# A graph max-aggregation kernel: mask quarters to ScalarE, transposed permutation to VectorE, last step reordered

## The edit

From graph 3 on ScalarE makes all four mask quarters (two before and two after it normalises graph n-2), where VectorE made quarters 0 and 1. VectorE makes the transposed permutation of all graphs with one comparison per tile, after the late tiles of the graph before are reduced and freed (in step 0 after the permutation); the two-pass form on ScalarE and its `distance` buffer go. In the last step VectorE finishes graph 6 (both merges and the layer norm) before it reduces the first rows of graph 7, and the last graph's tiles are gathered in the order 0, 1, 2, 5, 6, 7, 3, 4 and turned in five groups in place of four.

```diff
-LAST = [[0], [1, 2, 3], [5, 6, 7], [4]]
+LAST = [[0], [1, 2], [5, 6, 7], [3], [4]]
+LAST_ORDER = [0, 1, 2, 5, 6, 7, 3, 4]
 GATHER_ORDER = [0, 1, 2, 3, 5, 6, 7, 4]
...
 def scalar_mask(n):
-    return [[], [0, 1, 2, 3], [2, 3], [2, 3]][n] if n < 4 else [2, 3]
+    return [[], [0, 1, 2, 3], [2, 3]][n] if n < 3 else [2, 3, 0, 1]
...
             gathers(0, 0)
             gathers(1, 1)
-            with pool.Fori(1, B // 2) as pair:
+            with pool.Fori(1, B // 2 - 1) as pair:
                 gathers(2 * pair, 0)
                 gathers(2 * pair + 1, 1)
+            gathers(B - 2, 0)
+            gathers(B - 1, 1, LAST_ORDER)
...
-            def transpose_perm(n, side, tiles):
-
-                act.wait_ge(s_row, n + 1)
-                wait(act, s_turned, 2 * (n - 1))
-                for t in tiles:
-
-                    wait(act, s_permt, T * n + t - 1)
-                    nc.scalar.activation(distance[:, t % 2, :], rank_row[:, side, :],
-                                         ACT.Abs, bias=cst[:, CONST["minus_node"][0] + t:CONST["minus_node"][0] + t + 1]
-                                         ).then_inc(s_distance, 1)
-                    act.wait_ge(s_distance, T * n + t + 1)
-                    nc.scalar.activation(perm_t[:, side, t, :], distance[:, t % 2, :],
-                                         ACT.Relu, bias=1.0, scale=-1.0).then_inc(s_permt, 1)
...
                 if n + 3 < B:
-                    make_mask(n + 3)
+                    make_mask(n + 3, [2, 3])
                 if n >= 2:
                     for h in range(2):
                         normalise(n - 2, h)
+                if n + 3 < B:
+                    make_mask(n + 3, [0, 1])
                 if not late:
-                    transpose_perm(n, side, range(T))
                     copy_ranks(n + 2, side)
...
                     reduce_tiles(step, n - 1, 1 - side, LATE)
                     finish_agg(step, n - 1, 1 - side)
                     free_rows(step, LATE)
+                    transpose_perm(n, side)
...
-                    reduce_head(step, n, side)
+                        reduce_head(step, n, side)
                 if not late:
                     make_perm(step, n + 2)
-                if n + 3 < B:
-                    make_mask(n + 3)
-                if late:
+                if first:
                     transpose_perm(n, side)
                 if not first:
                     merge_first_rows(n - 1, 0)
-                reduce_tiles(step, n, side, EARLY[0])
-                free_rows(step, EARLY[0])
+                if not last:
+                    reduce_tiles(step, n, side, EARLY[0])
+                    free_rows(step, EARLY[0])
                 if not first:
                     merge_first_rows(n - 1, 1)
                     for h in range(2):
                         layer_norm(step, n - 1, h)
+                if last:
+                    reduce_head(step, n, side)
...
-                reduce_tiles(step, B - 1, 1, [t for t in tiles if t > 2])
+                reduce_tiles(step, B - 1, 1, [t for t in tiles if t > 0])
```

More of the change, by code:

```diff
@@ L215, in gnn_kernel @@
         low = sb("low", [P, B], F32)
-        distance = sb("distance", [P, 2, N], F16)
         n_above = sb("n_above", [P, 2, CLS], F32)
@@ L299, in gnn_kernel @@
         s_permt = sem("perm_t_made")
-        s_permt_late = sem("perm_t_of_the_last_two_made")
-        s_distance = sem("distance_made")
         s_turned = sem("agg_turned")
@@ L392, in spare, with gathers @@
                             gather(sp_rows[:, k % SPARE, :], sp_index[:, k:k + 1], s_sprows)
-            def gathers(n, side):
+            def gathers(n, side, order=GATHER_ORDER):
                 first = isinstance(n, int) and n == 0
@@ L397, in gathers @@
                 spare(n)
-                for t in GATHER_ORDER:
+                for t in order:
                     if not isinstance(n, int) or n > 0:
@@ L511, in turn_agg @@
                     if h == 0:
[L513 to L516, removed]
+                        pe.wait_ge(s_permt, n + 1)
                         wait(pe, s_aggt, 2 * n - 1)
@@ L634, in copy_ranks @@
                 act.wait_ge(s_row_ps, n + 1)
-                wait(act, s_permt, T * (n - 1))
+                wait(act, s_permt, n - 1)
                 for h in range(2):
@@ L1047, in transpose_perm @@
                 v.wait_ge(s_row, n + 1)
-                v.wait_ge(s_turned, 2 * (n - 1))
+                wait(v, s_turned, 2 * (n - 1))
                 for t in range(T):
@@ L1051, in transpose_perm @@
                                           const_of("node")[:, t:t + 1], None, ALU.is_equal)
-                ins.then_inc(s_permt_late, 1)
+                ins.then_inc(s_permt, 1)
             def reduce_head(step, n, side):
```

## The program it belongs to

```python
mask = A != 0
pri = -jnp.arange(N)                                  # N = 1024, S = 25
vals, idx = jax.lax.top_k(jnp.where(mask, pri, -inf), S)
feats = jnp.where((vals > -inf)[..., None], x[idx], -inf)
agg = feats.max(axis=2)
agg = jnp.where((mask.sum(-1) <= S)[..., None], jnp.maximum(agg, 0.0), agg)
h = jnp.concatenate([x, agg], axis=-1)
out = layernorm(x + relu(h @ W + b))
```

## Baseline

| | us |
|---|---|
| time before, median of 3 runs (393.38 to 394.35) | 393.65 |
| time of the profiled execution | 395.52 |
| its span in the trace | 393.3 |
| VectorE busy | 298.5 (76%) |
| TensorE busy | 271.4 (69%) |
| GpSimd busy | 262.9 (67%) |
| ScalarE busy | 236.4 (60%) |
| share of the chain that ended last: DVE / PE / POOL | 53% / 20% / 9% |

### Profiler output for the unedited kernel

How to read it: one execution, slowest core, us unless ns; L and a number is a source line. 1 busy time by engine, 2 the same in 40 slices (tenths; PEclk the granted TensorE clock), 3 DMA queues, 4 the chain that set the end, 5 groups by cost and what they waited for, 6 DMA issues and landing times.

```text
span 393.3 us, 7398 instructions
## 1 busy us (share of the span) xinstructions
PE 271.4 (69%) x2610; PEld 180.5 (46%) x2632; DVE 298.5 (76%) x1014; ACT 236.4 (60%) x296; POOL 262.9 (67%) x256
## 2 busy tenths in 40 slices
PE   0477491498569884997399819991998464916991
PEld 0256381386228551774177506850574242404540
DVE  3486998998898789968996889698778975087515
ACT  1398099999991799968985999449823002200402
POOL 2005787787787778777787778787777877777100
PEclk9999596589869896999599968997799958865597
DMA  7997649764828265828573431443134215422401
GB/s 296 411 403 286 179 154 348 274 199 148 271 55 307 51 245 171 301 63 238 184 258 104 107 95 42 109 122 81 48 108 138 57 48 153 108 53 53 122 2 53
DMA packets 34922, 63.38 MB, mean 161 GB/s; under 512 B 4929, under 2 KB 21569, under 8 KB 34882
## 3 DMA queue, kind: packets, MB, share of 16 engines
q1 hardware_dynamic: 19138, 42.87, 30.9%
q0 software_dynamic: 7680, 15.74, 15.6%
q10 hardware_dynamic: 8064, 4.27, 3.6%
HBM read 58.66 MB, written 4.19 MB: 160 GB/s over the span
## 4 chain that ended last, share of the span: by engine, by line
DVE 53%; PE 20%; POOL 9%; issue 8%; ACT 4%; DMA 4%; DVEq 1%; SPq 0%; POOLq 0%; another core or an unknown queue 0%
POOL rows L379 9%; DVE perm L942 5%; DVE agg L786 5%; PE bank L503 5%; PE bank L504 5%; PE bank L530 4%; DVE mask L883 4%; DVE tops L962 3%; DMA raw<-in_adj_t 3%; PE bank L553 2%; DVE high L904 2%; DVE rest L1146 2%; DVE lowest L1152 2%; DVE near L794 2%; DVE agg_t L1185 2%
## 5 line engine op out<-in xcount | busy, mean ns | idle before, releaser
L379 POOL DMA_INDIRECT rows<-in_table,index x240 | 260.9, 1087 | 102.0 <-issue 85.3
L530 PE MATMUL bank<-perm_t,agg 128*128 128x512 bf16 x122 | 51.9, 425 | 41.4 <-DVE rank L937 40.4
L503 PE MATMUL bank<-bits,perm 128*128 128x128 bf16 x512 | 58.8, 220 | 2.2 <-DVE perm L942 2.2
L504 PE MATMUL bank<-high,perm 128*128 128x128 bf16 x512 | 58.8, 220 | 0.0
L530 PE MATMUL bank<-perm_t,rest 128*128 128x512 bf16 x126 | 53.2, 422 | 7.8 <-DVE lowest L1152 7.7
L669 ACT ACTIVATE distance<-rank_row,cst 128x1024 f16<-128x1024 f16 x48 | 54.4, 1134 | 2.1 <-ACT z L690 2.1
L530 PE MATMUL bank<-perm_t,lowest 128*128 128x512 bf16 x128 | 53.1, 415 | 0.1
L503 PEld LDWEIGHTS bank<-bits,perm 128*128 128x128 bf16 x512 | 50.4, 98 | 4.3 <-issue 2.3
L673 ACT ACTIVATE perm_t<-distance 128x1024 bf16<-128x1024 f16 x48 | 50.7, 1057 | 1.5
L504 PEld LDWEIGHTS bank<-high,perm 128*128 128x128 bf16 x512 | 50.4, 98 | 0.1
L530 PEld LDWEIGHTS bank<-perm_t,agg 128*128 128x128 bf16 x128 | 13.6, 106 | 68.1 <-issue 48.4
(11 more groups left out here) (131 smaller groups left out, 507.3 us busy)
## 6 DMA issues: line engine op xcount, KB each, us to landing
raw<-in_adj_t SPq DMA_DIRECT2D x32, 1024.0 KB, 7.9
xt_in<-in_x_t SPq DMA_DIRECT2D x8, 512.0 KB, 3.7
x_in<-in_x SPq DMA_DIRECT2D x8, 512.0 KB
rows<-in_table,index POOLq DMA_INDIRECT x240, 2.8
out<-z ACTq DMA_DIRECT2D x15, 256.0 KB, 3.0
z<-in_x_first SPq DMA_DIRECT2D x1, 512.0 KB, 11.2
cst<-in_const ACTq DMA_DIRECT2D x1, 324.5 KB, 5.1
out<-z SPq DMA_DIRECT2D x1, 256.0 KB, 2.8
```

The lines of the kernel that those rows point to most:

```text
L379: pool.indirect_dma_start(dst, None, table, bass.IndirectOffsetOnAxis(ap=idx, axis=0)).then_inc(done, 16)
L503: nc.tensor.matmul(dst, weights, bits[:, t, :, 0:GB], start=(t == 0), stop=False)
L504: last = nc.tensor.matmul(dst, weights, high[:, t, :], start=False, stop=(t == T - 1))
L530: last = nc.tensor.matmul(aggt_ps[h][:, :], part, turned, start=(r == 0 and k == 0), stop=(complete and r == tiles[-1] and k == 2))
```

## A guess before measuring

GpSimd's 240 gathers bound the kernel. Engine moves cancel; in the last step, landing at 368.2 us plus 3, 11.5 and 1 us gives 384 instead of 393.3 us. It predicted 385 us, range 379 to 391.

## Timing with the edit

Faster: a run takes 2.7% less time than it did.

The change took 383.16 us (median of 4 runs, 382.67 to 383.74) against 393.62 us before, a ratio of 0.9732 (95% interval 0.9711 to 0.9753). Timed again beside other kernels it took 384.12 us against 393.69 us, a ratio of 0.9756 (0.9724 to 0.9788). The profiled execution has a span of 380.9 us; the one of before, 393.3 us, was 1.9 us longer than the median run, so of the 12.4 us between the two traces about 10.5 us are the change.

What follows compares the result with a forecast made beforehand.

Steps and rivals of the forecast that it cites:

- What bounds: Whole kernel: GpSimd's row of 240 gathers bounds it; VectorE's time counts only through the gathers and in the last graph.
- Mask quarters, 9.3 us: VectorE, five steps: two mask quarters lengthen a gather by about 1.87 us; taking them away gives back 9.3 us.
- Transposed permutations, 2 to 16 us, taken as 9: Six permutations moved to VectorE: each lengthens gathers by 0.34 to 2.67 us, 2 to 16 us in all, 9 in the middle.
- The 2.67 us: The one transposed permutation seen on VectorE lengthened its gather to 3.61 us, 2.67 us more; upper price for each moved one.
- these two parts cancel: Gathers: the 9.3 us from removed mask quarters and about 9 us for six added transposed permutations offset each other.
- The last step, 9 us: Last step: finishing the older graph first puts its work under the remaining gathers; 384 instead of 393.3 us, about 9 us gained.
- 3 us were estimated: Last step, after the last gather lands: one tile's reduction, split and six products take 3 us.
- the 2.51 us of a landing: Last gather: 2.51 us added to 365.65 us, so it lands at about 368.2 us.
- 1 us for a lower clock: End of the last step: 1 us added for a lower clock, after the 11.5 us that follow the merge.

## Afterwards

### Why the forecast of 385 us came out right, with terms that did not hold

The forecast had three terms: mask quarters taken off VectorE give back 9 us of gathers, six transposed permutations put onto VectorE take 9 us again, and the reordered last step gains 9 us. The change took 383.2 us (10.5 us less than before, ratio 0.9732). The main cause of the measured outcome is that VectorE no longer makes the mask quarters: with them put back into the changed kernel it took 390.6 us (ratio 0.9925), while with the reordered last step taken back, so that only the two engine moves were left, it took 382.5 us (0.9707). The relief works on two chains. In the old last step the gathers on GpSimd set the end: the last one started at 364.7 us before, at 364.9 us with the transposed permutations moved alone (392.3 us), and at 356.1 us with the mask quarters off VectorE as well. In the new last step VectorE's own instructions set the end, and without mask quarters it reaches the last graph's first rows 6.5 us earlier (350.1 against 356.6 us). The reordered last step alone took 383.9 us (0.9763) by another way, a shorter stretch behind the last gather, and both together 383.2 and 384.1 us. The gains do not add.

- *What bounds.* Right for the kernel before: 240 gathers in a row, the last starting at 364.7 us, and VectorE waiting 12.2 us for the last graph's first rows. It was wrong to carry this over to the changed kernel, with VectorE's time counting only through the gathers and in the last graph. After the change no wait of VectorE names gathered rows and the chain that ended last holds no GpSimd at all: 64% VectorE, 17% TensorE. With the mask quarters put back into the changed kernel VectorE reached the last graph's transposed permutation 6.6 us later (333.6 against 327.0 us), with no wait on rows. The two chains run nearly level: with the engine moves alone GpSimd itself waited 1.3 us for VectorE in each of three steps.
- *Mask quarters, 9.3 us.* The mechanism and the size hold for the gathers. With the transposed permutation on VectorE in either case, the gathers were busy 261.1 us with the mask quarters there and 249.4 us without; in the two forms with the new last step, 260.6 us with them and 254.0 and 251.1 us without. That is 6.6 to 11.7 us.
- *Transposed permutations, 2 to 16 us, taken as 9.* This is the term that failed. With the permutations moved alone the gathers were busy 261.1 us against 260.9 us before, and the kernel took 392.3 us, ratio 0.9951. The 2.67 us that one gather had grown by was rare elsewhere: it recurred at the same place with the last step reordered alone (3.61 us for the gather), but of the 40 permutations in five traces with all eight on VectorE one held a gather that long, and the others mostly lengthened two gathers by 0.24 to 0.34 us each, some 3.6 us for six (an estimate from these rows), of which 2.1 us come back because graph 6's long hold is gone. So "these two parts cancel" was wrong for the kernel before: the moves alone were worth 11 us. On top of the reordered last step they do gain nothing (383.9 against 383.2 and 384.1 us), but not through the gathers: there the transposed permutations lengthen VectorE's own chain by 6.7 us (383.9 to 390.6 us), a cost that the forecast left out, and the mask quarters give it back.
- *The last step, 9 us.* Alone it gained 9.7 us, by about the way described: the last gather started at 364.8 us, its rows landed at 367.2 us, the merge followed 2.9 us later (3 us were estimated) and the end 11.5 us after that. The forecast had the landing 1 us too late, since the 2.51 us of a landing run from the start of a gather and were added to the end of the last one. But as a term of a sum the last step failed, since on top of the engine moves it gained nothing (384.1 against 382.5 us on the same chip). In the old order VectorE reduces the first rows of graph 7 while TensorE multiplies for graph 6; in the new order it waits for those products, 6.9 and 4.5 us, and reduces the first rows only behind them, at 350.1 us. When rows come late that time is free. When they come early, rows lie ready and the wait sets the end: with the engine moves alone the same reduction began at 338.8 us.
- *1 us for a lower clock.* It did not show in the reordered last step, whose parts add up without it (2.9 and 11.5 us behind the landing). The clock mattered at another place, which the forecast left out. Before, TensorE was busy 3.0 of the 14 us from 345 us on, and then was granted 0.50 of its speed (1.2 of 2.4 GHz) for the next 13 us of work. In the changed kernel the granted clock was 1.00 from 345 to 353 us, over the same work, and with the engine moves alone that work took 6.5 us. In the traces the stretch from the landing of the last early rows to the final merge shrank by 5.9 us with the engine moves alone (24.6 to 18.7 us); the trace of before was 1.9 us longer than its median run.

So the total came out by luck. The forecast gave the engine moves nothing and the reordering 9 us; the end is the later of two chains, GpSimd's gathers and VectorE's own, and either part of the change already brings it down to about 383 us. Open stays whether the new order costs 1.6 us on top of the engine moves or nothing (the intervals touch), what decides in single runs whether a gather is held for 0.34 or 2.67 us, and what the mask quarters would give with the transposed permutations left on ScalarE, which no run tried.

### What to carry to other kernels

Where two engines' chains run side by side at nearly the same rate, price each part of a change on both chains and take the later end; two parts that each shorten the later chain do not add once the other one ends last. When the price of a part is read from one long stall and one short, count how often each occurs before taking the middle. A wait that a reorder moves off one resource lands on another: ask what the engine will wait for in the new order once the old wait is gone.

### What the runs showed of the hardware

A gather issued by GpSimd, 0.94 us as a rule, grew to 3.15 us beside two mask quarters (128x2048, int32 to bf16) on VectorE. From the timeline of the kernel before:

```profile
195.72 3.15 POOL L379 DMA_INDIRECT rows<-in_table,index  x1 [0.30 <-issue]
196.40 2.35 DVE L883 TENSOR_SCALAR mask<-raw 128x2048 bf16<-128x2048 int32 x2
```

It ended at 198.87 us, 0.12 us after VectorE's two instructions did. The Trainium skill, SBUF — State Buffer, section "SBUF: two separate sides" with its subsection "A bandwidth-pool intuition that's wrong (but worth ruling out)", describes an exclusive lock between VectorE and GpSimd, by which a transfer that GpSimd issues is blocked until about 115 ns after VectorE ends; these two rows agree with it, at 0.12 us. Of the five pairs of mask quarters in that trace that the change moves, three ended 0.12 us before their gather and two 0.8 us before it.

What surprised is how much less the eight short instructions of a permutation, 3.26 us in all, did: mostly 0.24 to 0.34 us on each of two gathers, which could end while the permutation still ran (a gather from 171.33 to 172.61 us, the permutation to 174.48 us), and once in the changed kernel the full hold, a gather of 3.65 us that ended 0.12 us after the permutation. TensorE's clock was the other one: before, TensorE waited 9.0 us at a stretch for a merge and the next block of work ran at 0.50 in 13 us; with the engine moves alone its longest wait for a merge was 2.6 us, and the same block ran at 1.00 in 6.5 us.
